# A DLRM head on one core: twelve tables picked in two float32r parts, the dense vector in free pair rows, vectors stored in runs of four

**Profile.** The page is one execution under the profiler, slowest core; times in us unless marked ns, Lnnn a source line. Parts: engine busy times, 40 slices in busy tenths (PEclk is TensorE's granted clock), DMA queues, the critical chain, the costliest instruction groups (busy, mean ns, idle before and its releaser), DMA issues.

```text
span 136.6 us, 3637 instructions
## 1 busy us (share of the span) xinstructions
PE 113.7 (83%) x1576; PEld 75.2 (55%) x1576; DVE 84.4 (62%) x147; ACT 58.3 (43%) x131; POOL 77.1 (56%) x70
## 2 busy tenths in 40 slices
PE   6939999999999999999647468688499664997994
PEld 2213445545454454554336358687499553986981
DVE  6899999797977969780000695920069960792112
ACT  4044327174371633615441681993326500675220
POOL 3788898888888978888777877777600000000000
PEclk9995999999999999999995555999959999599999
DMA  3799999999999921112212211221100000000000
GB/s 96 259 276 263 247 239 236 235 229 224 223 231 323 343 78 38 38 38 58 55 41 62 65 55 50 58 61 52 50 24 0 0 0 5 5 5 0 0 0 1
DMA packets 6327, 14.56 MB, mean 107 GB/s; under 512 B 2245, under 2 KB 2245, under 8 KB 6184
## 3 DMA queue, kind: packets, MB, share of 16 engines
q1 hardware_dynamic: 3990, 9.88, 28.6%
q0 software_dynamic: 2048, 4.20, 12.1%
q10 hardware_dynamic: 274, 0.26, 0.8%
HBM read 14.33 MB, written 0.00 MB: 105 GB/s over the span
## 4 chain that ended last, share of the span: by engine, by line
POOL 39%; PE 33%; issue 17%; ACT 5%; DMA 3%; DVE 1%
POOL rows L199 39%; PE gram L262 11%; PE shared L285 9%; PE shared L296 6%; PE shared L280 3%; PE turned L241 3%; ACT pairs L355 3%; DMA rows<-in_tbl,ids 2%; ACT vecs L364 2%; DMA ids<-in_ids 1%; PE turned L311 1%; ACT h L406 1%; DVE vecs L477 1%; DVE h L500 0%; DVE y L506 0%
## 5 line engine op out<-in xcount | busy, mean ns | idle before, releaser
L199 POOL DMA_INDIRECT rows<-in_tbl,ids x64 | 76.4, 1194 | 20.7 <-issue 19.2
L355 DVE COPY pairs<-gram 27x128 f32<-27x128 f32 (+6 forms) x80 | 23.2, 290 | 22.7 <-PE gram L262 21.5
L355 ACT COPY pairs<-gram 27x128 f32<-27x128 f32 (+6 forms) x80 | 20.5, 256 | 18.3 <-PE gram L262 17.3
L460 DVE TENSOR_TENSOR onehot<-offset,place 125x2048 bf16<-125x2048 f16 x20 | 23.6, 1222 | 5.6 <-PE shared L227 5.4
L378 ACT COPY vecs<-shared 128x512 f32<-128x512 f32 x10 | 11.8, 1183 | 30.5 <-PE shared L227 30.5
L262 PE MATMUL gram<-vecs 128*27 128x27 f32 x1024 | 14.7, 210 | 10.0 <-issue 9.6
L220 PE MATMUL shared<-onehot,table 125*128 125x512 bf16 x80 | 19.8, 389 | 2.5 <-DVE onehot L460 2.5
L224 PE MATMUL shared<-onehot,left 125*128 125x512 bf16 x80 | 19.9, 394 | 0.0
L227 PE MATMUL shared<-onehot,table_lo 125*128 125x512 bf16 x80 | 18.9, 379 | 0.0
L285 PE MATMUL shared<-pairs,w 128*128 128x128 f32 x128 | 18.7, 294 | 0.0
L262 PEld LDWEIGHTS gram<-vecs 128*27 128x27 f32 x1024 | 12.7, 121 | 10.1 <-issue 9.3
(11 more groups left out here) (25 smaller groups left out, 62.3 us busy)
## 6 DMA issues: line engine op xcount, KB each, us to landing
table<-in_tbl SPq DMA_DIRECT2D x10, 448.0 KB
pick_ids<-in_pick_ids SPq DMA_DIRECT2D x9, 256.0 KB, 12.8
rows<-in_tbl,ids POOLq DMA_INDIRECT x64, 3.6
w<-in_w_pairs SPq DMA_DIRECT2D x1, 1024.0 KB, 14.0
table<-in_tbl SPq DMA_DIRECT2D x10, 52.0 KB
w_dense_both<-in_w_dense SPq DMA_DIRECT2D x1, 512.0 KB, 11.3
w<-in_w SPq DMA_DIRECT2D x1, 512.0 KB, 13.6
pick_ids<-in_pick_ids ACTq DMA_DIRECT2D x1, 256.0 KB, 5.4
```

The costliest lines, as they stand in the source:

```text
L199: pool.indirect_dma_start(rows[:, t, f, :], None, a[f"tbl_{GATHER_TABLES[f]}"], bass.IndirectOffsetOnAxis(ids[:, t, f:f + 1], 0)).then_inc ...
L355: last = copy(to[:, :, :, j, :], src[:, first:first + CHUNKS, :, :])
L460: nc.vector.tensor_tensor(onehot[u % 2][:, c, :], offset[u % 2][:, :].unsqueeze(1).to_broadcast([PICK_PARTS, 4, BATCH]), place[:, c, :], A ...
```

**Starting point.**

| | before |
|---|---|
| median of 3 runs | 139.2 us (137.84 to 141.64) |
| profiled execution: span | 136.6 us |
| TensorE matmul busy | 113.7 us (83%) |
| VectorE busy | 84.4 us (62%) |
| GpSimd busy | 77.1 us (56%) |
| ScalarE busy | 58.3 us (43%) |
| shares of the chain that ended last | POOL 39%, PE 33%, issue 17%, ACT 5% |

**Task.**

```python
e = jnp.stack([tbl_0[ids[:, 0]], ..., tbl_25[ids[:, 25]]], axis=1)          # [512, 26, 128]
all_vecs = jnp.concatenate([dense_proj[:, None, :], e], axis=1)              # [512, 27, 128]
interactions = jnp.einsum('bnd,bmd->bnm', all_vecs, all_vecs)
rows, cols = np.triu_indices(27, k=1)
z = jnp.concatenate([dense_proj, interactions[:, rows, cols]], axis=1)
h = jnp.concatenate([z, dense_proj], axis=1)                                 # [512, 607]
h = jnp.maximum(h @ W_top1 + b_top1, 0.0)                                    # 512 wide
h = jnp.maximum(h @ W_top2 + b_top2, 0.0)                                    # 256 wide
y = h @ W_top3                                                               # [512, 1]
```

**Change tried.** Tables 0 and 1 move from the gathered to the picked ones: 12 picks and 56 gathers. Each picked table is split in two float32r parts, the upper by a ScalarE copy, the lower by one VectorE subtraction, and a pick is 16 matmuls. The one-hot matrix is float32r and made by eight VectorE operations with a constant instead of two with a tile of constants. `vecs` keeps four batch elements side by side for each vector. The dense vector's rows go by DMA into rows of `pairs` that the pairs leave free, and the matching rows of W1 are moved with 20 small DMAs; layer 1 then has five products of one kind instead of four and one. The pairs take two copies on top of one another instead of up to three, with five columns in place of four. The order of the work behind the picks changes.

```diff
-CHUNKS = 4
+CHUNKS = 5
-LAYERS = [[(27, 23), (10, 7)], [(27, 0), (14, 11)], [(27, 4), (19, 15), (4, 0)], [(27, 8), (22, 19), (7, 3)]]
+COPIES = [[(27, 5), (12, 8)], [(27, 0), (18, 13)], [(27, 22), (8, 6)], [(21, 18), (8, 1)]]
-PICK_TABLES = [6, 7, 18, 19, 20, 21, 22, 23, 24, 25]
+PICK_TABLES = [0, 1, 6, 7, 18, 19, 20, 21, 22, 23, 24, 25]
...
-        vecs = sb("vecs", [128, BATCH, VECS])
+        vecs = sb("vecs", [128, BATCH // RUN, VECS, RUN])
...
-        onehot = [sb(f"onehot{i}", [PICK_PARTS, PER_PART, BATCH], bf16) for i in range(2)]
+        onehot = [sb(f"onehot{i}", [PICK_PARTS, PER_PART, BATCH], fp32r) for i in range(2)]
+        high = [sb(f"high{i}", [PICK_PARTS, PER_PART, DIM], fp32r) for i in range(HIGH_BUFS)]
+        low = [sb(f"low{i}", [PICK_PARTS, PER_PART, DIM], fp32r) for i in range(2)]
...
+            sp.wait_ge(w1_in, 16)
+            sp.wait_ge(w1_dense_ready, 1)
+            for row, n, chunks, first in DENSE_AT:
+                for c in range(chunks):
+                    sp.dma_start(w1[row:row + n, c, :], w1_dense[first + c * n:first + (c + 1) * n, :]
+                                 ).then_inc(w1_rows_in, 16)
...
+                pe.wait_ge(high_ready, u + 1)
                 for c in range(PER_PART):
-                    nc.tensor.matmul(out, hi[:, c, :], onehot[u % 2][:, c, :], start=c == 0, stop=False)
-                pe.wait_ge(left_ready, u + 1)
-                mid = upper(left[u % 2][:, :, :])
+                    nc.tensor.matmul(out, high[u % HIGH_BUFS][:, c, :], onehot[u % 2][:, c, :], start=c == 0, stop=False)
+                pe.wait_ge(low_ready, u + 1)
                 for c in range(PER_PART):
-                    nc.tensor.matmul(out, mid[:, c, :], onehot[u % 2][:, c, :], start=False, stop=False)
-                pe.wait_ge(table_lo_ready, u + 1)
-                for c in range(PER_PART):
-                    last = nc.tensor.matmul(out, table_lo[u % 2][:, c, :], onehot[u % 2][:, c, :],
+                    last = nc.tensor.matmul(out, low[u % 2][:, c, :], onehot[u % 2][:, c, :],
                                             start=False, stop=c == PER_PART - 1)
...
-                            x = vecs[:, t * TILE + half * HALF + PER_QUAD * j + i, :]
+                        b = t * TILE + half * HALF + PER_QUAD * j + i
+                        x = vecs[:, b // RUN, :, b % RUN]
...
             turn(2, 0)
+            products(0, 0)
+            products(0, 1)
             turn(2, 1)
-            products(0)
-            products(1)
+            products(1, 0)
+            products(1, 1)
             turn(2, 2)
+            layer1(0, (0, 1))
             turn(2, 3)
-            layer1(0)
-            products(2)
+            layer1(0, (2, 3))
             layer2(0)
-            layer1(1)
+            products(2, 0)
+            layer1(1, (0, 1))
+            products(2, 1)
+            layer1(1, (2, 3))
...
+            def make_high(u):
+                act.wait_ge(table_in[u % TABLE_BUFS], 32 * (u // TABLE_BUFS + 1))
+                if u >= HIGH_BUFS:
+                    act.wait_ge(picked_ready, u - HIGH_BUFS + 1)
+                nc.scalar.copy(high[u % HIGH_BUFS][:, :, :], table[u % TABLE_BUFS][:, :, :]).then_inc(high_ready, 1)
...
-                for half in range(2):
-                    c = slice(4 * half, 4 * half + 4)
-                    nc.vector.tensor_tensor(onehot[u % 2][:, c, :],
-                                            offset[u % 2][:, :].unsqueeze(1).to_broadcast([PICK_PARTS, 4, BATCH]),
-                                            place[:, c, :], ALU.is_equal).then_inc(onehot_ready, 1)
+                for c in range(PER_PART):
+                    last = nc.vector.tensor_scalar(onehot[u % 2][:, c, :], offset[u % 2][:, :], float(c), None, ALU.is_equal)
+                    if c % 4 == 3:
+                        last.then_inc(onehot_ready, 1)
-                nc.vector.tensor_tensor(rest, words, upper(words), ALU.subtract).then_inc(left_ready, 1)
-                dve.wait_ge(left_ready, u + 1)
-                nc.vector.tensor_tensor(table_lo[u % 2][:, :, :], rest, upper(rest), ALU.subtract
-                                        ).then_inc(table_lo_ready, 1)
+                dve.wait_ge(high_ready, u + 1)
+                nc.vector.tensor_tensor(low[u % 2][:, :, :], table[u % TABLE_BUFS][:, :, :], high[u % HIGH_BUFS][:, :, :],
+                                        ALU.subtract).then_inc(low_ready, 1)
```

More of the change, by code:

```diff
@@ L18 @@
 PER_QUAD = HALF // QUADS
-CHUNKS = 4
[L22 to L25, removed]
-PICK_TABLES = [6, 7, 18, 19, 20, 21, 22, 23, 24, 25]
+CHUNKS = 5
+COPIES = [[(27, 5), (12, 8)],
+          [(27, 0), (18, 13)],
+          [(27, 22), (8, 6)],
+          [(21, 18), (8, 1)]]
+LAYERS = COPIES[:3] + [[(27, 22)] + COPIES[3]]
+DENSE_AT = [(27, 5, 5, 0), (32 + 27, 5, 5, 25), (96 + 21, 11, 5, 50), (64 + 27, 5, 4, 105)]
+DENSE_LAST = (64 + 27, 3, 4, 125)
+SPARE = (64 + 30, 2, 4)
+W1_ROW_LOADS = sum(chunks for _, _, chunks, _ in DENSE_AT) + 1
+PICK_TABLES = [0, 1, 6, 7, 18, 19, 20, 21, 22, 23, 24, 25]
 GATHER_TABLES = [f for f in range(TABLES) if f not in PICK_TABLES]
@@ L40 @@
 PICK_ID_BUFS = 4
+HIGH_BUFS = 3
 WARM_UPS = 12
-TURNS_AFTER = {1: [(0, 0)], 2: [(0, 1)], 3: [(0, 2)], 4: [(0, 3)], 5: [(1, 0)], 6: [(1, 1)], 7: [(1, 2)], 8: [(1, 3)]}
+RUN = 4
+TURNS_AFTER = {1: [(0, 0)], 2: [(0, 1)], 4: [(0, 2)], 5: [(0, 3)], 6: [(1, 0)], 7: [(1, 1)], 9: [(1, 2)], 10: [(1, 3)]}
 ACT_TURNS = NG * (TILES - 1)
+ACT_QUADS = (0, 2)
+DVE_QUADS = (1, 3)
 def build_dlrm(nc, a, y_out):
@@ L52, in build_dlrm @@
     bf16 = mybir.dt.bfloat16
+    fp32r = mybir.dt.float32r
     i32 = mybir.dt.int32
@@ L82, in build_dlrm @@
         identity = sb("identity", [128, 128])
-        h1 = [sb(f"h1_{i}", [128, S1, TILE]) for i in range(2)]
+        h1_both = sb("h1_both", [128, 2, HID1])
+        h1 = [h1_both[:, i, :].rearrange("p (s b) -> p s b", s=S1) for i in range(2)]
         h2 = sb("h2", [128, S2, BATCH])
+        w1_dense_both = h1_both[:, :, :]
+        w1_dense = h1_both[:, 0, :]
+        dense = h2[:, 0, :]
         y = sb("y", [1, BATCH])
@@ L109, in build_dlrm @@
         w1_dense_in = sem("w1_dense_in")
+        dense_rows_in = sem("dense_rows_in")
+        w1_rows_in = sem("w1_rows_in")
         w2_in = sem("w2_in")
@@ L121, in build_dlrm @@
         act_probe_zero = sem("act_probe_zero")
-        place_ready = sem("place_ready")
         offset_ready = sem("offset_ready")
         onehot_ready = sem("onehot_ready")
-        left_ready = sem("left_ready")
-        table_lo_ready = sem("table_lo_ready")
+        high_ready = sem("high_ready")
+        low_ready = sem("low_ready")
         picked_ready = sem("picked_ready")
@@ L145, in build_dlrm @@
         block = ctx.enter_context(nc.Block())
-        def upper(words):
-            return words.bitcast(bf16)[:, :, 1::2]
         def load_pick_ids(eng, u):
@@ L159, in load_table @@
             if u >= TABLE_BUFS:
-                eng.wait_ge(picked_ready, u - TABLE_BUFS + 1)
+                eng.wait_ge(low_ready, u - TABLE_BUFS + 1)
             of = a[f"tbl_{PICK_TABLES[u]}"].rearrange("(p r) d -> p r d", r=PER_PART)
@@ L172, in _ @@
             load_table(sp, 1)
-            sp.dma_start(dense[:, :], a["dense_t"]).then_inc(dense_in, 16)
+            sp.dma_start(dense, a["dense_t"]).then_inc(dense_in, 16)
             for u in range(2, PICKED):
@@ L176, in _ @@
                 load_table(sp, u)
-            sp.dma_start(w1_dense_both[:, :, :], a["w1_dense"]).then_inc(w1_dense_in, 16)
+            sp.dma_start(w1_dense_both, a["w1_dense"]).then_inc(w1_dense_in, 16)
             sp.dma_start(w1[:, :, :], a["w1_pairs"]).then_inc(w1_in, 16)
@@ L182, in _ @@
             sp.dma_start(w2[:, :, :], a["w2"]).then_inc(w2_in, 16)
+            for row, n, chunks, first in DENSE_AT:
+                of = a["dense_t"][first:first + n * chunks, :].rearrange("(c r) b -> r c b", r=n)
+                sp.dma_start(pairs[row:row + n, 0:chunks, :], of).then_inc(dense_rows_in, 16)
+            row, n, c, first = DENSE_LAST
+            sp.dma_start(pairs[row:row + n, c, :], a["dense_t"][first:first + n, :]).then_inc(dense_rows_in, 16)
+            row, n, c = SPARE
+            sp.dma_start(pairs[row:row + n, c, :], a["dense_t"][0:n, :]).then_inc(dense_rows_in, 16)
+            sp.wait_ge(w1_in, 16)
+            sp.wait_ge(w1_dense_ready, 1)
+            for row, n, chunks, first in DENSE_AT:
+                for c in range(chunks):
+                    sp.dma_start(w1[row:row + n, c, :], w1_dense[first + c * n:first + (c + 1) * n, :]
+                                 ).then_inc(w1_rows_in, 16)
+            row, n, c, first = DENSE_LAST
+            sp.dma_start(w1[row:row + n, c, :], w1_dense[first:first + n, :]).then_inc(w1_rows_in, 16)
             sp.wait_ge(y_ready, len(Y_TILES))
@@ L214, in pick @@
                     pe.wait_ge(picked_placed, u - 1)
```

(162 more changed lines are left out.)

7 lines of the change are left out of this document (removed).

**Estimate beforehand.** TensorE bounded the picking in the first half, and VectorE was to take over. About 6.5 us there plus 3 to 4 us behind it, in sum 10 us off 139.2, gave 129 us, range 121 to 140.

**Outcome.** Run time went down by 7.0%.

The changed kernel took 128.75 us (median of 4 runs, 128.19 to 131.14) against 139.96 us for the kernel before on the same chip: a ratio of 0.930, interval 0.920 to 0.940. The profiled execution took 128.9 us and its span is 127.0 us, 9.6 us under the 136.6 us of before.

The account below looks back on a forecast made before the run.

Parts of the forecast that it names:

- 4.5 and 2.48: Up to the first products: picking phase ending some 4.5 us earlier, at about 63 us, and a 2.48 us gather wait gone.
- the second half: Behind the picking: one copy step fewer per tile, quicker writes and spread placements should give 3 to 4 us more.
- Float32r at the rate of bf16: Picks on TensorE: float32r streams as bf16 does, 3.9 us a table, 47 us for twelve; two passes would give about 154.
- VectorE takes over, 4.5 us a table: Picking stage: eight compares, 3.3 us, plus a 1.22 us subtraction make VectorE the bound; twelve tables take 54 us.
- ScalarE, put at 4.3 us a table: Picking stage: offset 0.72 us, upper part 1.2 and two placements at most 1.2 each; ScalarE follows VectorE closely.
- The half slope: One-source compares on VectorE: half the float32 subtraction's slope, 415 ns each; at full slope 6.7 us a table, about 154 us.
- The wait for a gather before the first products falls away: Before the first products: the 2.48 us wait goes, since they now need 32 gathers instead of 40.
- The product work itself stays: Behind the picking: the work of the products was expected to stay unchanged.
- the row moves should land before layer 1 begins: Ahead of layer 1: the 20 small weight DMAs were expected to land before it begins.
- one copy step fewer, quicker writes in runs of four and placements spread out: Behind the picking: these, with two placements of 2.19 us in front of layer 1 spread, should give 3 to 4 us.

**Why the prediction came out right, and what in it was wrong.**

The forecast, 129 us after 139.2, was met with 128.75, but by two errors that cancel; that the total fits so closely is luck. The stage up to the first products, from which the forecast expected about 6.5 us (its terms, 4.5 and 2.48, make 7.0), won 10.1, and the second half, from which 3 to 4 us were expected, lost 0.5 in sum.

**Main cause of the gain: the pick per table is shorter on TensorE, which sets the picking stage.** Two float32r passes of 1.82 us replace three bf16 passes of 1.73 us, and a table with its turn (the transposes of a gathered group) costs 4.1 instead of 5.6 us. Twelve tables were through at 60.0 us, where ten had needed until 66.7: 6.7 of the 10.1 us. With a third pass put back the first products started 19.8 us later, at 80.5 us, and the kernel took 146.0 us (one run). The shorter picks pay in full only with the gathers in time, of which more below.

**Float32r at the rate of bf16: right,** within 5% (227 against 216 ns a matmul, a pass divided by eight).

**"VectorE takes over, 4.5 us a table": wrong, if only just.** Compares of 512 elements were put at 415 ns, at half the slope of a float32 subtraction. One does last 414 ns (median), but eight in a row take 2.87 us, as neighbours overlap. A table costs VectorE 3.9 us and TensorE 4.1, so TensorE kept the bound, and the stage ended 6.7 us earlier instead of 4.5. VectorE too was busy for all of 20 to 40 us, so there was little left to win from still shorter passes; no run tests that. ScalarE, put at 4.3 us a table, needed 2.9 (0.73 + 1.05 + 0.58 + 0.54). The half slope fits the Trainium skill, "VectorE: DVE Perf Modes", "What auto-detection actually checks", which gives a one-source operation a 2x mode where source and destination are in SBUF with outermost dimensions both even or equal; the trace agrees, 414 ns for 512 elements, with a float16 source and a float32r result.

**The wait for a gather before the first products falls away: right, but the reason given was not needed.** 3.1 us of TensorE idle fell to 0.3 us. The forecast put it to the two tables moved, 32 gathers needed instead of 40. With ten tables picked and 64 gathers the products started as early, at 58.8 us, and the kernel took 128.94 us, the same. Two other things brought the gathers forward. The new order puts the turn of one more group behind the first products, so that 36 gathers would do. And the gathers were issued faster: from 8 to 60 us one kept GpSimd for 1,197 ns on average instead of 1,491. Before, TensorE had finished the picks and stood waiting for the 40th gather; with order and gathers as they were, shorter picks alone would have left the start of the products near 70.8 us. This is argued from the trace; what the order and the faster gathers are worth alone was not run.

**"The product work itself stays" and "the row moves should land before layer 1 begins": the first failed through the second.** The 20 small moves of W1's rows did land in time (72 us, layer 1 at 78.5). But the first tile's products ran beside them and beside gathers, and took 11.2 us; with the moves left out they took 5.4 us and the kernel 123.81 us, so some 4.9 us of gain were given back there. It takes both: in 2 us at a granted clock of 1.00 TensorE got through 137 records beside gathers alone, 120 beside moves alone and 71 beside both. With the moves kept and the last 14 gathers held back behind the first tile's products, those took 6.1 us, and the second tile's, now beside gathers, 8.7. Held back behind both tiles' products, the two took 14.5 us to the next turn, against 17.3 in the changed kernel and 12.7 without the moves; the runs scatter from 124.0 to 129.1 us, so that all of the 4.9 us can be had with the moves kept is not shown. What joins the two with TensorE's issue is not shown either; the layout is excluded, as with the vectors back in runs of one the first products stayed slow, at 12.4 us. The clock is not the root: it was at its lower level, 1.2 GHz, from about 66 to 75 us in the profiled run, where TensorE had been idle at times from 62 to 65, but another run of the same kernel with a mean granted clock of 0.987 took 128.61 us.

**Behind the start of layer 1: 2.8 us were won, as hoped for, but not all for the reason given.** The forecast named one copy step fewer, quicker writes in runs of four and placements spread out. The trace shows something else: in the kernel before, TensorE waited on issue for 1.85, 1.30 and 1.99 us inside the products of the third and fourth tile, 5.1 us in all. In the new order the halves of these tiles, 128 records each, have layer-1 matmuls between them and run in about 2 us without such a wait; a new wait of 3.0 us for VectorE ahead of the last layer 1 takes part of that back. This was read from the traces and not undone alone. The quicker placements are hidden in the picks, and the products pay for the step of four: with runs of one put back alone, three of these halves ran in 1.27 us each instead of 1.97 to 2.00.

**What to carry to other kernels.**

When a stage is bound by TensorE at full clock, count its passes first: one pass fewer per table shortened the stage although two tables were added. Then look at what else the next stage waits for: here the gathers had to come earlier as well. Treat a batch of small DMAs as work that has a place in time: landing before the reader needs it is not enough, if dense, tiny matmuls run beside it and beside indirect gathers. And before crediting a total that came out as forecast, split the span at two or three events; here 3.3 us lost and 2.8 us won were hidden in it.

**What the runs showed of the hardware.**

- Small SBUF-to-SBUF moves by SyncE's queue (0.67 us of the queue each) together with indirect gathers cut the rate of tiny matmuls to 71 records in 2 us at a granted clock of 1.00, where it was 120 beside the moves alone and 137 beside gathers alone; the gaps are 0.2 to 0.4 us and put down to issue.
- Dense 27-column products also pause where no rows are moved: in the kernel before for 0.85 us after 178 records, 1.96 us after the next 128 and, in a later tile, 1.85 us after 255. A record is a weight load and a matmul, so 128 records are 256 instructions; the page lists 12 instruction packets of 0.20 MB together for the whole run, about 16 KB each. The Trainium skill, "Runtime: NRT & Kernel Launch", "Instruction fetch mechanics", says that instructions arrive in blocks of 256 and that the cost of crossing a block is mostly hidden. The block fits this trace: counted in TensorE's instructions (weight loads, matmuls and semaphore waits), these pauses and the 1.99 us one come at numbers 962, 1,218, 2,241 and 2,753, and in the kernel without the row moves at 961, 1,218 and 1,474, 256 or a multiple of it apart within one. Not every such boundary pauses, and that the pause is the fetch was not tested; if it is, the hiding does not hold for these products.
- Float32r weights load in 188 ns where bf16 ones took 98, yet a pass is only 5% longer: from 20 to 40 us weight loads were under way for 16.55 us while the matmuls filled all 20.00.
- A ScalarE copy of 512 elements from PSUM took 1,184 ns when written at a step of 27 elements and 582 ns in runs of four; with runs of one put back it took 1,221 ns.
- An indirect gather kept GpSimd for 0.94 us while VectorE stood idle, for 1.09 us beside the one-source compares of the changed kernel, and for up to 1.98 us beside the two-source compares and subtractions of the kernel before.
